# The last two of sixteen tiles of a recommender kernel, back inside the hardware loop

## Chip, cores and metric
One core of a Trainium2 chip. The metric is the device time of one execution in microseconds (us), the median of the runs shown.

## What is computed
A recommender forward pass for 2048 samples, all in float32. A three-layer perceptron turns 13 dense features into a vector of 128; one row of 128 is looked up in each of 26 tables (6250 rows each); all 27 vectors of a sample are multiplied with each other, and the 351 distinct products, behind the perceptron's vector, go through a projection to 512 columns.

```python
h = relu(dense @ W0 + b0); h = relu(h @ W1 + b1); b_mlp_out = h @ W2 + b2
emb = vmap(lambda tbl, idx: tbl[idx])(emb_tables, emb_indices)
T = concatenate([b_mlp_out[:, None, :], transpose(emb, (1, 0, 2))], axis=1)   # B x 27 x 128
Z = einsum('bnd,bmd->bnm', T, T)
combined = concatenate([b_mlp_out, Z[:, row, col]], axis=1)    # row < col: 351 pairs
return combined @ Wp + bp
```

## The kernel before
The batch is cut into 16 tiles of 128 samples. Two tiles, the slots s = 0 and s = 1, make a step, so there are STEPS = 8 steps. Each engine runs its own instruction list and meets the others only through semaphores.

**GpSimd (POOL, L247 to L258).** It fetches the rows of tables 0 to 24 by indirect gathers (in slot 1 all of them but table 23): for each tile 25 (slot 0) or 24 (slot 1) `indirect_dma_start`, each bringing one table's 128 rows into `rows[s]`. It is written out, with no loop, and waits only for the transposes of the tile two before (L250) to have freed the buffer. Over the 16 tiles these are 392 gathers.

**SyncE (SP, L226 to L237)** fetches for slot 1 the rows of one table (BY_ROW, number 23) by 128 small DMAs in a loop of eight rounds.

**The last table (number 25)** is not gathered. Its 6250 rows lie in SBUF as 50 cuts of 125 rows (`hot_table`). VectorE (DVE) compares the index row of a step's 256 samples, `hot_row[:, i]`, with the row numbers of a cut, which gives a 0/1 matrix `hot` (`hot_set`, L499 to L507, five cuts a call, L504), and TensorE (PE) multiplies it with the cut and adds up over the 50 cuts in `hot_ps` (`hot_rows`, L274 to L284, product at L281). Each product is two records in the trace. The 50 products of a step are spread by hand over TensorE's list: 25 of step i + 1 are made ahead during step i (the first three in slot 0 at L343 and L351, then three in each of the groups of slot 1 at L317, and the last two at L345 and L354), the other 25 in slot 0 of their own step (L314).

**A step on TensorE (L306 to L360).** In each slot: seven groups k of up to four tables, each waiting for its gathers (L318) and then transposing the rows (L324) into `trans_ps`; in slot 0 a block of the perceptron (L296 to L303) and five or more products of L281 go before each group. VectorE (L536) and ScalarE (ACT, L420) in turn copy the transposes to `vecT`. Then come 256 small products of the vectors with each other (`gram_ps`, L336), the projection of the perceptron's part (L341), a wait for VectorE's turning of the products (L552) and ScalarE's packing (L439), three transposes of the packed pairs (`pair_ps`, L348), a wait for VectorE's copy to `pairT` (L554), and six projection products into `out_ps` (L358). ScalarE copies the result out (L443) and issues the store (L445).

**The last step.** On TensorE, ScalarE and VectorE the body is a Python function `step(i, more)`. It stands in a hardware loop for steps 0 to 6 and is written out once more, with `more` False, for step 7 (tiles 14 and 15). That copy leaves out what is done ahead for a next step: 25 products on TensorE, seven calls of `hot_set` on VectorE (35 compare instructions), and the copy of the next features on ScalarE (L423).

**The prologue on VectorE (L456 to L527)** makes gather indices, sets `denseT` (L477) and `pairT` (L478) to one, works out `hot_row`, and makes the first seven sets of step 0.

Of the kernel before, what the change touches and what calls it, by code (L numbers as in the profile page):

```python
# [19 lines left out]
def recommender_kernel(nc, dense, indices, w0, b0, w1, b1, w2, b2, tables, wp, bp, out):  # L20
# [6 lines left out]
    P = 128  # L27
    Q = 32
    BATCH, FEATURES = dense.shape
    TABLES, VOCAB, D = tables.shape  # L30
    H0, H1, OUT = w0.shape[1], w1.shape[1], wp.shape[1]
    TILES = BATCH // P
    SLOTS = 2
# [46 lines left out]
    with ctx:  # L80
        def sb(name, shape, dt=fp32):
            return ctx.enter_context(nc.sbuf_tensor(name, shape, dt))
# [23 lines left out]
        hot_raw = sb("hot_raw", [P, BATCH], i32)  # L106
        hot_row = sb("hot_row", [P, STEPS, SLOTS, P])
        hot_table = sb("hot_table", [CUT, CUTS, D])
        hot = sb("hot", [P, RING * SET, SLOTS * P])
        near_raw = hot[0:1, 0:BATCH // (SLOTS * P), :].rearrange("a r c -> a (r c)").bitcast(i32)  # L110
        dense_sb = sb("dense_sb", [P, TILES, FEATURES])
        denseT = sb("denseT", [FEATURES + 1, TILES * P])
        features = sb("features", [FEATURES + 1, SLOTS * P])
# [147 lines left out]
        def _(pe):  # L261
# [43 lines left out]

            def step(i, more):  # L306

                for s in range(SLOTS):
                    for k in range(GROUPS):
                        g = GROUPS * s + k  # L310
                        if s == 0:
                            mlp_block(i, k)
                            if k < SETS - AHEAD:
                                hot_rows(i, (AHEAD + k) * SET, (AHEAD + k + 1) * SET)  # L314
                        elif more:

                            hot_rows(i + 1, BESIDE * (k + 1), min(BESIDE * (k + 2), AHEAD * SET - 2))  # L317
# [23 lines left out]
                    pe.matmul(out_ps[:, :], vecT[s][:, :, 0], wp_mlp[:, :], start=True, stop=False)  # L341
                    if s == 0 and more:
                        hot_rows(i + 1, 0, BESIDE - 1)  # L343
                    elif more:
                        hot_rows(i + 1, AHEAD * SET - 2, AHEAD * SET - 1)  # L345
# [3 lines left out]
                    mm.then_inc(pairs_done, 1)  # L349
                    if s == 0 and more:  # L350
                        hot_rows(i + 1, BESIDE - 1, BESIDE)  # L351
                    elif more:
                        hot_rows(i + 1, AHEAD * SET - 1, AHEAD * SET)
# [6 lines left out]
                    mm.then_inc(projected, 1)  # L360

            with pe.Fori(0, STEPS - 1) as i:
                step(i, True)
            step(STEPS - 1, False)

        @block.scalar
        def _(act):
# [41 lines left out]

            def step(i, more):  # L410
                for s in range(SLOTS):
                    for k in range(GROUPS):
# [3 lines left out]
                        if g % 2:  # L416
# [4 lines left out]
                                           trans_ps[1][:, 0:m, :], ACT.Copy).then_inc(copied_act, 1)  # L421
                        if s == 1 and k == 2 and more:
                            act.activation(features[:, :], denseT[:, bass.ds((i + 1) * (SLOTS * P), SLOTS * P)],  # L423
                                           ACT.Copy).then_inc(features_ready, 1)
                        if s == 0 and k == SETS - AHEAD:

                            act.wait_ge(hot_used, SETS * (i + 1))
                            for z in range(SLOTS):
# [17 lines left out]
                                  out_sb[s][:, :]).then_inc(stored[s], 16)  # L446

            with act.Fori(0, STEPS - 1) as i:
                step(i, True)
            step(STEPS - 1, False)  # L450
            for s in range(SLOTS):
# [3 lines left out]
        def _(dve):  # L455
# [54 lines left out]
            dve.wait_ge(cut_ready, 1)  # L510
            raw = hot_raw[:, :].rearrange("q (p i s) -> q i s p", i=STEPS, s=SLOTS)
            for k, (a, b) in enumerate(((0, 1), (1, 4), (4, STEPS))):
                part = hot_row[:, a:b, :, :]
                under = scratch[:, 0:(b - a) * SLOTS * P].rearrange("q (i s p) -> q i s p", s=SLOTS, p=P)
                dve.tensor_scalar(part, raw[:, a:b, :, :], last_row, floor, ALU.min, ALU.max).then_inc(hot_step, 1)
                dve.wait_ge(hot_step, 3 * k + 1)
                dve.tensor_scalar(under, part, zero, wrap, ALU.is_lt, ALU.mult).then_inc(hot_step, 1)
                dve.wait_ge(hot_step, 3 * k + 2)
                dve.tensor_tensor(part, part, under, ALU.add).then_inc(hot_step, 1)
                dve.wait_ge(hot_step, 3 * k + 3)  # L520
                if k == 0:
                    for q in range(RING):
                        hot_set(0, q)
# [3 lines left out]
            dve.memset(gram_ps[:, :, :], 0.0).then_inc(gram_zeroed, 1)  # L527
            def step(i, more):
                for s in range(SLOTS):
                    for k in range(GROUPS):  # L530
# [10 lines left out]
                        if s == 0 and k <= 2:  # L541
                            hot_set(i, AHEAD + RING + k)
                        if s == 0 and 3 <= k <= 4 and more:
                            hot_set(i + 1, k - 3)
                        if s == 1 and k in (0, 2, 3) and more:
                            hot_set(i + 1, {0: 2, 2: 3, 3: 4}[k])
                        if s == 1 and k == 5 and more:
                            hot_set(i + 1, AHEAD)
# [5 lines left out]
                    dve.tensor_copy(pairT[0:PAIRS, :, :], pair_ps[0:PAIRS, 0:CHUNKS, :]).then_inc(pairs_copied, 1)  # L554
                if more:
                    hot_set(i + 1, AHEAD + 1)

            with dve.Fori(0, STEPS - 1) as i:
                step(i, True)
            step(STEPS - 1, False)  # L560


# [25 lines left out]
```

## Time and profile before

| what | us |
|---|---|
| median of 3 runs (515.98 to 518.05) | 517.83 |
| the profiled execution's own time | 517.87 |
| its span, first to last instruction | 515.8 |
| TensorE busy / VectorE / ScalarE / GpSimd | 436.2 / 220.6 / 119.8 / 373.1 |

The profile is one execution. Engines are PE (TensorE matmul), PEld (its weight loads), DVE (VectorE), ACT (ScalarE), POOL (GpSimd), SP (SyncE); a q behind the name is its instruction queue. "[0.22 <-DVE pairT L554]" means that the engine stood idle for 0.22 us before the row and that the named instruction ended the idle time; "<-issue" means that nothing shown released it. The time outside the span is 517.87 - 515.8 = 2.07 us.

### The profile page before, as it was taken

How to read it: one execution, taken by the hardware profiler on the slowest of the kernel's cores; microseconds unless marked ns; L12 is line 12 of the kernel's file. 1: busy time of each engine (PE TensorE's matmuls, PEld its weight loads, DVE VectorE, ACT ScalarE, POOL GpSimd, SP SyncE). 2: the span in 40 equal slices, each digit the busy share in tenths (PEclk: the TensorE clock that was granted, in tenths of full speed). 3: DMA queues.
4: the chain of work that ended last, by engine and by line, in shares of the span. 5: the costliest groups of instructions: out<-in, count | busy, mean ns of one | idle time of the engine just before them, and what ended most of it. 6: DMA issues, size and time to landing. Idle time of an engine off the chain costs nothing.

```text
span 515.8 us, 15614 instructions
## 1 busy us (share of the span) xinstructions
PE 436.2 (85%) x5728; PEld 320.0 (62%) x5728; DVE 220.6 (43%) x519; ACT 119.8 (23%) x197; POOL 373.1 (72%) x400
## 2 busy tenths in 40 slices
PE   4499795898979989898979889898979886897736
PEld 2378573576756767486756767585757765576333
DVE  7965343263544425263543425453544435251211
ACT  3002221122212322122212322122312322122221
POOL 6777777777777777777777777777777777777730
PEclk9789897999999999899999999999999999999666
DMA  9973343333334343433434343333434333343420
GB/s 239 243 136 53 55 79 52 73 59 52 72 54 73 53 75 54 73 55 53 75 52 77 52 72 56 71 55 57 73 52 75 52 75 52 54 76 55 67 38 22
DMA packets 23330, 36.92 MB, mean 72 GB/s; under 512 B 11824, under 2 KB 13744, under 8 KB 23183
## 3 DMA queue, kind: packets, MB, share of 16 engines
q0 software_dynamic: 12544, 25.72, 33.2%
q1 hardware_dynamic: 5492, 4.84, 4.0%
q10 hardware_dynamic: 5276, 6.13, 3.7%
q8 instruction: 11, 0.18, 0.1%
q14 instruction: 7, 0.06, 0.0%
HBM read 32.45 MB, written 4.19 MB: 71 GB/s over the span
## 4 chain that ended last, share of the span: by engine, by line
PE 38%; POOL 26%; issue 14%; SPq 14%; DVE 3%; ACT 3%; DMA 1%; POOLq 0%; ACTq 0%; DVEq 0%
POOL rows L255 26%; PE hot_ps L281 15%; PE gram_ps L336 7%; SPq L236 6%; PE out_ps L358 6%; PE trans_ps L324 4%; SPq L223 4%; PE mlp_ps L299 3%; PE mlp_ps L296 2%; DVE prod L552 2%; SPq L231 2%; ACT pairs L439 1%; PE pair_ps L348 1%; DVE pairT L554 1%; SPq L216 1%
## 5 line engine op out<-in xcount | busy, mean ns | idle before, releaser
L255 POOL DMA_INDIRECT rows<-in_L_rec_emb_tables_dram,row_idx x392 | 372.2, 950 | 121.5 <-issue 119.0
L281 PE MATMUL hot_ps<-hot,hot_table 125*128 125x256 f32 x800 | 201.8, 391 | 9.0 <-DVE hot L504 9.0
L281 PEld LDWEIGHTS hot_ps<-hot,hot_table 125*128 125x128 f32 x800 | 147.3, 194 | 47.5 <-issue 27.4
L504 DVE TENSOR_SCALAR hot<-hot_row,cut_row 125x256 f32 (+1 forms) x400 | 124.7, 377 | 38.1 <-PE hot_ps L281 35.5
L536 DVE COPY vecT<-trans_ps 128x512 f32<-128x512 f32 (+1 forms) x56 | 59.4, 1061 | 136.1 <-PE trans_ps L324 134.4
L420 ACT ACTIVATE vecT<-trans_ps 128x512 f32<-128x512 f32 (+1 forms) x56 | 60.4, 1079 | 107.1 <-PE trans_ps L324 105.0
L336 PE MATMUL gram_ps<-vecT 128*27 128x27 f32 x4096 | 58.5, 198 | 26.4 <-issue 8.1
L324 PE MATMUL trans_ps<-ident,rows 128*128 128x128 f32 x400 | 63.6, 278 | 15.5 <-DMA rows<-in_L_rec_emb_tables_dram,row_idx 9.4
L336 PEld LDWEIGHTS gram_ps<-vecT 128*27 128x27 f32 x4096 | 48.7, 108 | 40.6 <-issue 23.9
L324 PEld LDWEIGHTS trans_ps<-ident,rows 128*128 128x128 f32 x400 | 51.0, 144 | 28.0 <-issue 11.2
L358 PE MATMUL out_ps<-wp_pair,pairT 117*128 117x512 f32 (+1 forms) x96 | 51.4, 676 | 4.5 <-DVE pairT L554 4.5
L552 DVE STREAM_TRANSPOSE prod<-gram_ps 128x864 f32<-128x864 f32 x16 | 17.3, 1083 | 78.3 <-PE gram_ps L336 78.3
L358 PEld LDWEIGHTS out_ps<-wp_pair,pairT 117*128 117x128 f32 (+1 forms) x96 | 19.0, 212 | 29.1 <-issue 20.5
L299 PE MATMUL mlp_ps<-h,w_sb 128*128 128x256 f32 x128 | 30.3, 379 | 0.0
L401 ACT ACTIVATE h<-mlp_ps 128x256 f32<-128x256 f32 x32 | 12.8, 400 | 68.7 <-PE mlp_ps L296 62.5
L432 ACT ACTIVATE prod<-prod 128x169 f32<-128x169 f32 x16 | 5.5, 345 | 99.6 <-DVE prod L552 99.6
L443 ACT ACTIVATE out_sb<-out_ps 128x512 f32<-128x512 f32 x16 | 9.6, 597 | 74.2 <-PE out_ps L358 74.2
L299 PEld LDWEIGHTS mlp_ps<-h,w_sb 128*128 128x128 f32 x128 | 23.1, 190 | 2.5
L348 PE MATMUL pair_ps<-ident,pairs 128*117 128x128 f32 x48 | 10.1, 323 | 14.8 <-ACT pairs L439 14.8
L296 PE MATMUL mlp_ps<-features,w_sb 14*128 14x256 f32 x64 | 22.2, 426 | 0.0
L341 PE MATMUL out_ps<-wp_mlp,vecT 128*128 128x512 f32 x32 | 22.0, 774 | 0.2
L554 DVE COPY pairT<-pair_ps 117x384 f32<-117x384 f32 x16 | 8.9, 558 | 31.0 <-PE pair_ps L348 31.0
(42 smaller groups left out, 108.3 us busy)
## 6 DMA issues: line engine op xcount, KB each, us to landing
rows<-in_L_rec_emb_tables_dram SPq DMA_DIRECT2D x1024, 0.5 KB
rows<-in_L_rec_emb_tables_dram,row_idx POOLq DMA_INDIRECT x392, 2.5
out_dram<-out_sb ACTq DMA_DIRECT2D x16, 256.0 KB, 2.8
hot_table<-in_L_rec_emb_tables_dram SPq DMA_DIRECT2D x5, 560.0 KB
hot_raw<-in_r_emb_indices_dram ACTq DMA_DIRECT2D x1, 1024.0 KB, 7.0
w_sb<-in_L_rec_W_dram ACTq DMA_DIRECT2D x1, 512.0 KB
wp_pair<-in_L_rec_Wp_dram SPq DMA_DIRECT2D x14, 26.0 KB
hot_table<-in_L_rec_emb_tables_dram SPq DMA_DIRECT2D x5, 65.0 KB
```

Source lines behind the costliest of these rows:

```text
L236: sp.dma_start(rows[ROW_SLOT][first + p:first + p + 1, BY_ROW, :].bitcast(u8), table_bytes[:, bass.ds(start, ROW_BYTES)]).then_inc(near_ga ...
L255: pool.indirect_dma_start(out=rows[s][:, n, :], out_offset=None, in_=table_rows, in_offset=bass.IndirectOffsetOnAxis(ap=row_idx[:, n, t:t ...
L281: mm = pe.matmul(hot_ps[:, 0:SLOTS * P], hot_table[:, c, :], hot[0:CUT, c % (RING * SET), :], start=(c == 0), stop=(c == CUTS - 1))
L296: mm = pe.matmul(dst, w0_sb[:, c * P:(c + 1) * P], features[:, :], start=True, stop=True)
L299: mm = pe.matmul(dst, w1_sb[:, k, (c - K0) * P:(c - K0 + 1) * P], h0[:, k, :], start=(k == 0), stop=(k == K0 - 1))
L324: mm = pe.transpose(trans_ps[g % 2][:, n % GROUP, :], rows[s][:, n, :], ident[:, :])
L336: mm = pe.matmul(gram_ps[Q * j:Q * j + N, g // 16, (g % 16) * N:(g % 16 + 1) * N], v, v, start=True, stop=True)
L358: mm = pe.matmul(out_ps[:, :], pairT[0:k, c, :], wp_pair[0:k, c, :], start=False, stop=(c == CHUNKS - 1))
L420: act.activation(vecT[s][:, :, 1 + GROUP * k:1 + GROUP * k + m].rearrange("d b n -> d n b"), trans_ps[1][:, 0:m, :], ACT.Copy).then_inc(co ...
L504: made = dve.tensor_scalar(hot[0:CUT, (q % RING) * SET + k, :], hot_row[0:CUT, bass.ds(i, 1), :, :].rearrange("q i s p -> q (i s p)"), cut ...
L536: dve.tensor_copy(vecT[s][:, :, 1 + GROUP * k:1 + GROUP * k + m].rearrange("d b n -> d n b"), trans_ps[0][:, 0:m, :]).then_inc(copied_dve, 1)
L552: dve.transpose(prod[:, 0:N, :], src).then_inc(turned, 1)
```

## The change
On TensorE, ScalarE and VectorE the loop runs all eight steps and the written-out copy is gone, with the flag `more`. In step 7 the work for a next pair of tiles, which doesn't exist, is therefore done too. For it `hot_row` gets a ninth entry, set to zero by VectorE in the prologue, and `denseT` two more tiles of columns, filled by the memset of L477 with ones. The sums that come of it are read by nobody. GpSimd's and SyncE's lists are not touched.

```diff
--- before.py
+++ after.py
@@ -104,12 +104,12 @@
         cut_i = sb("cut_i", [P, CUTS], i32)
         cut_row = sb("cut_row", [P, CUTS])
         hot_raw = sb("hot_raw", [P, BATCH], i32)
-        hot_row = sb("hot_row", [P, STEPS, SLOTS, P])
+        hot_row = sb("hot_row", [P, STEPS + 1, SLOTS, P])
         hot_table = sb("hot_table", [CUT, CUTS, D])
         hot = sb("hot", [P, RING * SET, SLOTS * P])
         near_raw = hot[0:1, 0:BATCH // (SLOTS * P), :].rearrange("a r c -> a (r c)").bitcast(i32)
         dense_sb = sb("dense_sb", [P, TILES, FEATURES])
-        denseT = sb("denseT", [FEATURES + 1, TILES * P])
+        denseT = sb("denseT", [FEATURES + 1, (TILES + SLOTS) * P])
         features = sb("features", [FEATURES + 1, SLOTS * P])
         w0_sb = sb("w0_sb", [FEATURES + 1, H0])
         w1_sb = sb("w1_sb", [P, K0, H1])
@@ -303,7 +303,7 @@
                         mm = pe.matmul(dst, w2_sb[:, k, :], h1[:, k, :], start=(k == 0), stop=(k == K1 - 1))
                 mm.then_inc(mlp_done, 1)
-            def step(i, more):
+            with pe.Fori(0, STEPS) as i:
                 for s in range(SLOTS):
                     for k in range(GROUPS):
@@ -312,7 +312,7 @@
                             mlp_block(i, k)
                             if k < SETS - AHEAD:
                                 hot_rows(i, (AHEAD + k) * SET, (AHEAD + k + 1) * SET)
-                        elif more:
+                        else:
                             hot_rows(i + 1, BESIDE * (k + 1), min(BESIDE * (k + 2), AHEAD * SET - 2))
                         pe.wait_ge(gathered[s][k], 16 * len(pool_tables(s, k)) * (i + 1))
@@ -339,17 +339,17 @@
                     pe.wait_ge(out_copied, SLOTS * i + s + 1)
                     pe.wait_ge(wp_loaded, 16 * (2 + len(WP_LOADS)))
                     pe.matmul(out_ps[:, :], vecT[s][:, :, 0], wp_mlp[:, :], start=True, stop=False)
-                    if s == 0 and more:
+                    if s == 0:
                         hot_rows(i + 1, 0, BESIDE - 1)
-                    elif more:
+                    else:
                         hot_rows(i + 1, AHEAD * SET - 2, AHEAD * SET - 1)
                     pe.wait_ge(packed, SLOTS * i + s + 1)
                     for c in range(CHUNKS):
                         mm = pe.transpose(pair_ps[0:PAIRS, c, :], pairs[:, c, :], ident[:, :])
                     mm.then_inc(pairs_done, 1)
-                    if s == 0 and more:
+                    if s == 0:
                         hot_rows(i + 1, BESIDE - 1, BESIDE)
-                    elif more:
+                    else:
                         hot_rows(i + 1, AHEAD * SET - 1, AHEAD * SET)
                     pe.wait_ge(ones_ready, 2)
                     pe.wait_ge(pairs_copied, SLOTS * i + s + 2)
@@ -358,10 +358,6 @@
                         mm = pe.matmul(out_ps[:, :], pairT[0:k, c, :], wp_pair[0:k, c, :],
                                        start=False, stop=(c == CHUNKS - 1))
                     mm.then_inc(projected, 1)
-
-            with pe.Fori(0, STEPS - 1) as i:
-                step(i, True)
-            step(STEPS - 1, False)
         @block.scalar
         def _(act):
@@ -407,7 +403,7 @@
                         act.activation(vecT[s][:, :, 0], src[:, s * P:(s + 1) * P], ACT.Identity,
                                        bias=b2_sb[:, 0:1]).then_inc(mlp_copied, 1)
-            def step(i, more):
+            with act.Fori(0, STEPS) as i:
                 for s in range(SLOTS):
                     for k in range(GROUPS):
                         g = GROUPS * s + k
@@ -419,7 +415,7 @@
                             m = len(group_tables(k))
                             act.activation(vecT[s][:, :, 1 + GROUP * k:1 + GROUP * k + m].rearrange("d b n -> d n b"),
                                            trans_ps[1][:, 0:m, :], ACT.Copy).then_inc(copied_act, 1)
-                        if s == 1 and k == 2 and more:
+                        if s == 1 and k == 2:
                             act.activation(features[:, :], denseT[:, bass.ds((i + 1) * (SLOTS * P), SLOTS * P)],
                                            ACT.Copy).then_inc(features_ready, 1)
                         if s == 0 and k == SETS - AHEAD:
@@ -444,10 +440,6 @@
                     act.wait_ge(out_copied, SLOTS * i + s + 2)
                     act.dma_start(out_rows[bass.ds(SLOTS * i + s, 1), :, :].rearrange("a p n -> (a p) n"),
                                   out_sb[s][:, :]).then_inc(stored[s], 16)
-
-            with act.Fori(0, STEPS - 1) as i:
-                step(i, True)
-            step(STEPS - 1, False)
             for s in range(SLOTS):
                 act.wait_ge(stored[s], 16 * (STEPS + 1))
@@ -509,15 +501,16 @@
             dve.wait_ge(hot_loaded, 16)
             dve.wait_ge(cut_ready, 1)
             raw = hot_raw[:, :].rearrange("q (p i s) -> q i s p", i=STEPS, s=SLOTS)
+            dve.memset(hot_row[:, STEPS, :, :], 0.0).then_inc(hot_step, 1)
             for k, (a, b) in enumerate(((0, 1), (1, 4), (4, STEPS))):
                 part = hot_row[:, a:b, :, :]
                 under = scratch[:, 0:(b - a) * SLOTS * P].rearrange("q (i s p) -> q i s p", s=SLOTS, p=P)
                 dve.tensor_scalar(part, raw[:, a:b, :, :], last_row, floor, ALU.min, ALU.max).then_inc(hot_step, 1)
-                dve.wait_ge(hot_step, 3 * k + 1)
+                dve.wait_ge(hot_step, 3 * k + 2)
                 dve.tensor_scalar(under, part, zero, wrap, ALU.is_lt, ALU.mult).then_inc(hot_step, 1)
-                dve.wait_ge(hot_step, 3 * k + 2)
+                dve.wait_ge(hot_step, 3 * k + 3)
                 dve.tensor_tensor(part, part, under, ALU.add).then_inc(hot_step, 1)
-                dve.wait_ge(hot_step, 3 * k + 3)
+                dve.wait_ge(hot_step, 3 * k + 4)
                 if k == 0:
                     for q in range(RING):
                         hot_set(0, q)
@@ -525,7 +518,7 @@
             for q in range(RING, AHEAD + RING):
                 hot_set(0, q)
             dve.memset(gram_ps[:, :, :], 0.0).then_inc(gram_zeroed, 1)
-            def step(i, more):
+            with dve.Fori(0, STEPS) as i:
                 for s in range(SLOTS):
                     for k in range(GROUPS):
                         g = GROUPS * s + k
@@ -540,11 +533,11 @@
                             dve.sem_inc(near_free, 1)
                         if s == 0 and k <= 2:
                             hot_set(i, AHEAD + RING + k)
-                        if s == 0 and 3 <= k <= 4 and more:
+                        if s == 0 and 3 <= k <= 4:
                             hot_set(i + 1, k - 3)
-                        if s == 1 and k in (0, 2, 3) and more:
+                        if s == 1 and k in (0, 2, 3):
                             hot_set(i + 1, {0: 2, 2: 3, 3: 4}[k])
-                        if s == 1 and k == 5 and more:
+                        if s == 1 and k == 5:
                             hot_set(i + 1, AHEAD)
                     dve.wait_ge(gram_done, SLOTS * i + s + 1)
                     src = bass.AP(tensor=gram_ps[:, :, :].tensor, offset=gram_ps[:, :, :].offset,
@@ -552,12 +545,7 @@
                     dve.transpose(prod[:, 0:N, :], src).then_inc(turned, 1)
                     dve.wait_ge(pairs_done, SLOTS * i + s + 1)
                     dve.tensor_copy(pairT[0:PAIRS, :, :], pair_ps[0:PAIRS, 0:CHUNKS, :]).then_inc(pairs_copied, 1)
-                if more:
-                    hot_set(i + 1, AHEAD + 1)
-
-            with dve.Fori(0, STEPS - 1) as i:
-                step(i, True)
-            step(STEPS - 1, False)
+                hot_set(i + 1, AHEAD + 1)
 
 # ---- launch: one core; inputs and outputs as the reference has them ----
```

## Rows read from the trace of the kernel before
**Rows 1.** The page: granted TensorE clock in 40 slices, tenths of full speed.
```profile
PEclk9789897999999999899999999999999999999666
```
**Rows 2.** Groups of instructions on POOL, and the timeline's row of its last gather.
```profile
L255 POOL DMA_INDIRECT rows<-in_L_rec_emb_tables_dram,row_idx x392 | 372.2, 950 | 121.5 <-issue 119.0 <-DVE row_idx L475 2.3 <-PE trans_ps L324 0.3
...
494.28 0.94 POOL L255 DMA_INDIRECT rows<-in_L_rec_emb_tables_dram,row_idx  x1 [0.30 <-issue]
```
**Rows 3.** Timeline of PE, tile 15: start, duration, engine, line, tile, count, idle before.
```profile
496.46 1.33 PE L324 MATMUL trans_ps<-ident,rows 128*128 128x128 f32 x5 [3.13 <-DMA rows<-in_L_rec_emb_tables_dram,row_idx]
499.04 1.90 PE L336 MATMUL gram_ps<-vecT 128*27 128x27 f32 x144 [1.24 <-DVE vecT L536]
502.60 1.52 PE L336 MATMUL gram_ps<-vecT 128*27 128x27 f32 x112 [1.66 <-issue]
...
506.54 0.99 PE L348 MATMUL pair_ps<-ident,pairs 128*117 128x128 f32 x3 [0.41 <-ACT pairs L439]
508.27 4.38 PE L358 MATMUL out_ps<-wp_pair,pairT 117*128 117x512 f32 x6 [0.74 <-DVE pairT L554]
```
**Rows 4.** Timeline of ACT's queue: the stores of tile 13 and of tile 15.
```profile
450.13 0.34 ACTq L445 DMA_DIRECT2D out_dram<-out_sb  x1
...
513.31 0.35 ACTq L445 DMA_DIRECT2D out_dram<-out_sb  x1
```
**Rows 5.** DMA queues, stretch 499 to 503 us: packets, MB, share of 16 engines.
```profile
q8 instruction: 1, 0.02, 1.8%
```
**Rows 6.** Busy time of PE in stretches: length, busy (instructions), granted clock, DMA share, GB/s.
```profile
499.00:504.00 5.00, 3.30 (x256) 0.50 0.03 7
...
442.80:446.40 3.60, 2.64 (x11) 1.00 0.26 51
```
**Rows 7.** Timeline of PE, tile 13, the last odd tile inside the loop.
```profile
435.32 0.65 PE L324 MATMUL trans_ps<-ident,rows 128*128 128x128 f32 x4 [1.98 <-DMA rows<-in_L_rec_emb_tables_dram,row_idx]
...
437.02 0.42 PE L324 MATMUL trans_ps<-ident,rows 128*128 128x128 f32 x1
438.05 2.58 PE L336 MATMUL gram_ps<-vecT 128*27 128x27 f32 x169 [0.61 <-ACT vecT L420]
...
445.26 0.59 PE L348 MATMUL pair_ps<-ident,pairs 128*117 128x128 f32 x3 [0.84 <-ACT pairs L439]
...
446.50 2.85 PE L358 MATMUL out_ps<-wp_pair,pairT 117*128 117x512 f32 x6 [0.22 <-DVE pairT L554]
```
**Rows 8.** Timeline of PE, tiles 5, 9 and 11, also inside the loop.
```profile
202.23 3.70 PE L336 MATMUL gram_ps<-vecT 128*27 128x27 f32 x225 [0.61 <-ACT vecT L420]
...
210.99 4.54 PE L358 MATMUL out_ps<-wp_pair,pairT 117*128 117x512 f32 x6 [0.22 <-DVE pairT L554]
...
318.59 1.97 PE L336 MATMUL gram_ps<-vecT 128*27 128x27 f32 x142 [0.60 <-ACT vecT L420]
...
326.91 2.85 PE L358 MATMUL out_ps<-wp_pair,pairT 117*128 117x512 f32 x6 [0.22 <-DVE pairT L554]
...
374.19 0.65 PE L324 MATMUL trans_ps<-ident,rows 128*128 128x128 f32 x4 [0.61 <-DMA rows<-in_L_rec_emb_tables_dram,row_idx]
...
376.42 3.40 PE L336 MATMUL gram_ps<-vecT 128*27 128x27 f32 x209 [0.60 <-ACT vecT L420]
```
**Rows 9.** Timeline of DVE: one call of hot_set beside tile 13's projection.
```profile
446.36 1.54 DVE L504 TENSOR_SCALAR hot<-hot_row,cut_row 125x256 f32 x5
```
**Rows 10.** DVE's memset of pairT (groups by form), and PE's wait in tile 1 (timeline).
```profile
L478 DVE MEMSET pairT<- 128x384 f32 x1 | 0.4, 378 | 0.0
...
84.50 1.11 PE L324 MATMUL trans_ps<-ident,rows 128*128 128x128 f32 x4 [4.78 <-DMA rows<-in_L_rec_emb_tables_dram]
```
**Rows 11.** POOL's gathers: one of the prologue, then grouped over 425 to 449 and 470 to 495 us.
```profile
7.81 1.52 POOL L255 DMA_INDIRECT rows<-in_L_rec_emb_tables_dram,row_idx  x1 [0.30 <-issue]
...
L255 POOL DMA_INDIRECT rows<-in_L_rec_emb_tables_dram,row_idx x20 | 18.9, 947 | 6.1 <-issue 6.1
...
L255 POOL DMA_INDIRECT rows<-in_L_rec_emb_tables_dram,row_idx x21 | 19.8, 943 | 6.4 <-issue 6.4
```

## The prediction
> **What bounds the kernel now.** The first view is the groups of instructions on POOL. GpSimd makes 392 gathers of 0.95 us with a gap of 0.30 us before each; that gap is 119.0 of its 121.5 us of idle time; it waits for TensorE 0.3 us in all, which is no more than the gap itself [rows 2]. So GpSimd runs at its own pace, (372.2 + 119.0) / 392 = 1.25 us a gather, from the prologue to the last gather at 494.28 us, and nothing that TensorE, VectorE or ScalarE do in the loop holds it back. TensorE is busier by the share of busy time, but a busy TensorE is not what sets the end: in tile 13 it stands idle for 1.98 us and in tile 15 for 3.13 us until a gather lands [rows 3, 7]. By then it has caught up.
>
> The second view is TensorE's timeline after the last gathers. The rows that group 5 of tile 15 needs land at 496.46 us, and table 24, the last gather, is there when the fifth of the five transposes wants it [rows 3]. The end is therefore that landing and what must follow it for one tile: transposes, vector products, turning and packing, pair transposes, projection, copy, store. This tail, from 496.46 us to the end of the projection at 508.27 + 4.38 = 512.65 us, takes 16.19 us. The store is issued at 513.31 us and the span ends 2.49 us later [rows 4]. The change touches the tail, and it can save time only there or at GpSimd.
>
> Two things in the tail are unlike the same stretch of the tiles in the loop. One is a stop of 1.66 us in the middle of the vector products, with no releaser ("issue"); in that stretch the DMA engines carry one packet of an instruction queue, 0.02 MB [rows 3, 5]. The written-out copy is code that TensorE has not run before, and it is loaded as it goes. The other is the clock: it is 0.50 of full speed (1.2 GHz) while tile 15's vector products run and 1.00 (2.4 GHz) behind tile 13's [rows 6], and the last slices of the page stand at 6 tenths [rows 1]. TensorE had been waiting for gathers before it fell, with nothing to fill the waits. The six projection products take 4.38 us in the tail and 2.85 us in tile 13 [rows 3, 7].
>
> **The change, part by part.** The best estimate of tile 15 in the loop is tile 13 in the loop, which also waits for its gathers. Since the two tiles differ by 49 gathers of GpSimd, 49 x 1.25 us = 61.2 us, and 435.32 + 61.2 = 496.5 us is the landing seen in tile 15, the comparison is of like with like. I go through it from the landing.
>
> 1. Landing to the first vector product. Before: 499.04 - 496.46 = 2.58 us. In the loop two products of the hot table stand between group 5 and the last transpose: 438.05 - 435.32 = 2.73 us [rows 3, 7]. Cost: +0.15 us. In tile 11 the same takes 376.42 - 374.19 = 2.23 us [rows 8]; that is the other bound, -0.35 us. I take tile 13, whose wait before it is the nearer one. The last gather's rows are needed at 437.02 - 435.32 = 1.70 us behind the landing, later than before, so it is not a new wait.
> 2. First vector product to the pair transposes. Before 506.54 - 499.04 = 7.50 us with the stop of 1.66 us; in the loop 445.26 - 438.05 = 7.21 us. Saving 0.29 us. The stop goes, but most of it comes back: the loop's vector products are spread over a longer time (many short issue gaps) and ScalarE's and VectorE's work behind them is the same. The one product put in before the pair transposes costs nothing, since TensorE still waits 0.84 us for ScalarE's packing behind it; without that cover it would cost some 0.6 us.
> 3. Pair transposes to projection. 508.27 - 506.54 = 1.73 us before, 446.50 - 445.26 = 1.24 us in the loop. Saving 0.49 us: the transposes run at the full clock. The product put in here lies beside VectorE's copy, and TensorE still waits 0.22 us behind it.
> 4. The projection: 4.38 us to 2.85 us, saving 1.53 us.
> 5. From its end to the store's issue: 513.31 - 512.65 = 0.66 us before; in the loop 450.13 - 449.35 = 0.78 us [rows 4, 7]. Cost +0.12 us. What follows, 2.49 us, stays; ScalarE's and TensorE's way out of the loop lies beside it. If new code had to be loaded there, a stop like the 1.66 us would still be inside the 2.49 us.
>
> Sum: +0.15 - 0.29 - 0.49 - 1.53 + 0.12 = -2.04 us.
>
> The other 21 products on TensorE lie before the landing: three in slot 0, where nothing waits for tile 14, and the rest in slot 1, before transposes for which TensorE waits 1.98 us in tile 13 even with the same products in front of them [rows 7]. Cost 0. If TensorE were not early, each would cost about 0.4 us. VectorE's 35 compares are seven sets of about 1.54 us; the last one runs beside the projection (446.36 to 447.90 us, with the projection ending at 449.35 us) and nobody waits for it [rows 7, 9]. ScalarE's extra copy of features is one instruction in slot 1, before the landing: 0.
>
> The prologue. VectorE's memset of the new entry has 256 columns and that of `denseT` grows by 256; at 378 ns for 384 columns this is 0.25 us each, 0.5 us together [rows 10]. It delays `denseT`, the hot sets and so TensorE's step 0, but not the gather indices, which are made before. TensorE waits 4.78 us in tile 1 for SyncE's row DMAs, which don't depend on it, and swallows the 0.5 us there. On GpSimd, bounds: at most one gather stretched as the one of the prologue beside VectorE's work, 1.52 - 0.95 = 0.57 us [rows 11]; at least nothing. I take nothing, as the mean of all 392 gathers, 950 ns, leaves room for few such ones [rows 2], and keep 0.57 us for the range.
>
> Beside VectorE's compares in the loop GpSimd's gathers take 947 ns, and in the last stretch, which has none, 943 ns [rows 11]; the 30 compares that newly fall before 495 us would so cost some 24 x 4 ns = 0.1 us, which I leave in the range. The Trainium skill (SBUF — State Buffer, "The 'DVE blocks DMA' trap (SWDGE)") says that VectorE in a two-port mode keeps GpSimd from writing the descriptors of its DMAs; by that rule these compares could stretch the gathers, and it is taken up as a rival below.
>
> So the profiled execution's 517.87 us becomes 517.87 - 2.04 = **515.8 us**. The median of the runs, 517.83 us, is the same within 0.04 us, so nothing is to be converted.
>
> **Rivals.** *(a) The clock falls again at the projection.* In tile 5, inside the loop and with all the filling products, the projection took 4.54 us, and the way from the first vector product to its end was 215.53 - 202.23 = 13.30 us, where tile 9 took 329.76 - 318.59 = 11.17 us [rows 8]. With 2.73 us before it the tail is 16.03 us, 0.16 us less than now; with the 0.12 us: 517.8 us, no change. For it: tile 15 waits for gathers, as it did before its clock fell. Against it: tile 13 waits likewise and its projection runs at full speed.
>
> *(b) More is saved.* 2.23 us and then 11.17 us, the best of tiles 11 and 9, make 13.40 us instead of 16.19 us: with the 0.12 us, -2.67 us, 515.2 us. For it: two of the values were seen. Against: not in one tile that waited for its gathers.
>
> *(c) Slower: the compares hold up GpSimd.* GpSimd is the bound, so what it loses comes out whole at the end. Its place is step 7, 455 to 495 us, with 30 new compares of 1.54 / 5 = 0.31 us. If each kept GpSimd waiting for its whole length it would be 9.2 us: 515.8 + 9.2 = 525.0 us. It turns the sign once more than 2.04 us of the 9.2 us are lost. This is what the rule named above would do here. Against it stand the 947 ns beside the same compares in the loop [rows 11]; for it only the longer gathers of the prologue.
>
> *(d) The change doesn't do what it says to the code loading:* TensorE still stops in tile 15, because the loop's body is loaded anew each time. Then 1.66 us come on top of tile 13's times: 517.5 us. Against it: tile 13's 7.21 us, at the pace of the other tiles in the loop, leave no room for a stop of that length on top of tile 15's own 7.50 - 1.66 us plus its short gaps.
>
> **How the numbers follow.** A measurement of this kernel tells about 0.5% from no change, that is 2.6 us, or a time below 515.24 us or above 520.4 us. Chances: the forecast, 515.3 to 516.8 us, 0.58; (a) 0.15; (b) 0.17, which with the runs' own spread (515.98 to 518.05 us before) may pass the bound; (c) 0.03; (d) 0.03; something unseen 0.04. Faster by over 0.5%: (b) and a part of the forecast's spread, 0.25. Slower: (c) and half of the unseen, 0.05. Within: 0.70. The range takes in (b), less a little for the spread of the runs, and reaches up to nearly (a), where the bounds of 0.57 and 0.1 us on GpSimd also lie: 514.6 to 517.6 us.
>
> **What would show each step.** In the profile after, GpSimd's last gather should start within 0.6 us of 494.28 us. TensorE should stand idle before group 5 of tile 15 and start it near 496.5 us; its projection there should take 2.85 us and end near 510.5 us; no issue gap over 1 us should stand in tile 15's vector products, and no packet of the instruction queue in 499 to 503 us; the last slices of the clock should be near 9 tenths. The forecast is wrong if a gather in step 7 takes over 1 us as a rule, if the projection of tile 15 takes over 4 us, or if the end comes later than 3.3 us behind the projection's end, which would be the way out of the loop.

## The result and the profile after

The changed kernel takes 514.06 us (median of 8 runs, 513.09 to 514.59), the kernel before 517.94 us (8 runs beside them, 515.98 to 519.79): ratio 0.9932, 95% interval 0.9908 to 0.9955. The change saves 3.9 us. That figure hangs on a mixture: the kernel before falls in two groups of times, and of its 65 timed runs here 26 took 515.5 to 516.9 us (median 515.9) and 39 took 517.5 to 519.8 us (median 518.7). Against the first group the gain is 1.8 us, against the second 4.7 us. Forecast were 515.8 us and a range of 514.6 to 517.6 us: the sign was right, the gain by the medians nearly twice the forecast's 2.04 us. The profiled execution after took 513.29 us, its span is 511.4 us.

TensorE's timeline in tile 15, beside [rows 3]:
```profile
497.13 0.65 PE L324 MATMUL trans_ps<-ident,rows 128*128 128x128 f32 x4 [2.06 <-DMA rows<-in_L_rec_emb_tables_dram,row_idx]
...
499.36 2.33 PE L336 MATMUL gram_ps<-vecT 128*27 128x27 f32 x256 [0.60 <-ACT vecT L416]
501.62 1.23 PE L341 MATMUL out_ps<-wp_mlp,vecT 128*128 128x512 f32 x2
...
504.08 0.59 PE L348 MATMUL pair_ps<-ident,pairs 128*117 128x128 f32 x3 [0.80 <-ACT pairs L435]
...
505.32 2.84 PE L358 MATMUL out_ps<-wp_pair,pairT 117*128 117x512 f32 x6 [0.22 <-DVE pairT L547]
```
The store on ACT's queue (beside [rows 4]) and GpSimd's last gather (beside [rows 2]):
```profile
508.95 0.34 ACTq L441 DMA_DIRECT2D out_dram<-out_sb  x1
```
```profile
494.76 0.94 POOL L255 DMA_INDIRECT rows<-in_L_rec_emb_tables_dram,row_idx  x1 [0.30 <-issue]
```
The 256 vector products stand in one row, with no stop, and the next product starts 2.26 us behind the first. Piece by piece, in us:

| piece of tile 15 | before | after | change | forecast |
|---|---|---|---|---|
| last landing of group 5, at | 496.46 | 497.13 | +0.67 | 0 |
| to the first vector product | 2.58 | 2.23 | -0.35 | +0.15 |
| to the pair transposes | 7.50 | 4.72 | -2.78 | -0.29 |
| to the projection | 1.73 | 1.24 | -0.49 | -0.49 |
| projection | 4.38 | 2.84 | -1.54 | -1.53 |
| to the store's issue | 0.66 | 0.79 | +0.13 | +0.12 |
| to the end of the span | 2.49 | 2.45 | -0.04 | 0 |
| sum (spans 515.8 and 511.4) | | | -4.40 | -2.04 |

One row carries the miss. The page's clock, its instruction queue's packets, then the stretch of the vector products (columns as in [rows 6], with each engine's own busy time):
```profile
PEclk9799898899999999999999999999999999999999
```
```profile
q8 instruction: 6, 0.10, 0.1%
```
```profile
499.40:501.60 2.20, 2.20 (x256) 2.18 (x256) 0.78 (x3) 0.00 (x0) 0.00 (x0) 1.00 0.00 0
```
The last slices stand at 9 tenths (6 before, [rows 1]); the instruction queue q8, which is taken to be TensorE's, as its packets lie at TensorE's stops, carries 6 packets instead of 11, and in tile 15's vector products GpSimd and the DMA engines do nothing at all.

In tile 13 of the same profile, also in the loop and at full clock, the same products take 442.70 - 438.00 = 4.70 us, with gathers beside them. (In the kernel before they took 4.70 us in tile 13 too, there at a clock of 0.82.)
```profile
438.00 2.33 PE L336 MATMUL gram_ps<-vecT 128*27 128x27 f32 x146 [0.60 <-ACT vecT L416]
...
442.70 1.23 PE L341 MATMUL out_ps<-wp_mlp,vecT 128*128 128x512 f32 x2
```
```profile
438.00:442.70 4.70, 3.93 (x257) 3.15 (x257) 0.85 (x4) 0.00 (x0) 3.48 (x5) 1.00 0.40 53
```

### The profile page after: what moved, and what is told of

Its sections match the earlier page's. It is cut to its first block, busy times and chain, and to the rows that moved or that the text cites. A ratio compares the mean times of both kernels' runs of the same rounds, so it can differ in the third digit from the quotient of the medians.

```text
span 511.4 us, 15824 instructions
## 1 busy us (share of the span) xinstructions
PE 437.6 (86%) x5778; PEld 324.3 (63%) x5778; DVE 229.5 (45%) x555; ACT 119.9 (23%) x198; POOL 373.6 (73%) x400
## 4 chain that ended last, share of the span: by engine, by line
PE 33%; POOL 31%; issue 15%; SPq 14%; ACT 3%; DVE 3%; DMA 1%; POOLq 0%; ACTq 0%; DVEq 0%
POOL rows L255 31%; PE hot_ps L281 14%; SPq L236 6%; PE gram_ps L336 6%; PE out_ps L358 4%; SPq L223 4%; PE trans_ps L324 4%; PE mlp_ps L299 2%; PE mlp_ps L296 2%; SPq L231 2%; DVE prod L545 1%; ACT pairs L435 1%; PE pair_ps L348 1%; DVE pairT L547 1%; SPq L216 1%
## 5 line engine op out<-in xcount | busy, mean ns | idle before, releaser
L281 PE MATMUL hot_ps<-hot,hot_table 125*128 125x256 f32 x850 | 213.9, 390 | 8.5 <-DVE hot L496 8.4
L281 PEld LDWEIGHTS hot_ps<-hot,hot_table 125*128 125x128 f32 x850 | 156.1, 194 | 49.0 <-issue 28.6
L496 DVE TENSOR_SCALAR hot<-hot_row,cut_row 125x256 f32 (+1 forms) x435 | 134.2, 373 | 39.8 <-PE hot_ps L281 38.5
L358 PE MATMUL out_ps<-wp_pair,pairT 117*128 117x512 f32 (+1 forms) x96 | 45.5, 610 | 3.3 <-DVE pairT L547 3.2
L358 PEld LDWEIGHTS out_ps<-wp_pair,pairT 117*128 117x128 f32 (+1 forms) x96 | 17.0, 190 | 25.1 <-issue 15.3
```

Source lines behind the costliest of these rows:

```text
L281: mm = pe.matmul(hot_ps[:, 0:SLOTS * P], hot_table[:, c, :], hot[0:CUT, c % (RING * SET), :], start=(c == 0), stop=(c == CUTS - 1))
L358: mm = pe.matmul(out_ps[:, :], pairT[0:k, c, :], wp_pair[0:k, c, :], start=False, stop=(c == CHUNKS - 1))
L496: made = dve.tensor_scalar(hot[0:CUT, (q % RING) * SET + k, :], hot_row[0:CUT, bass.ds(i, 1), :, :].rearrange("q i s p -> q (i s p)"), cut ...
```

## The experiments

**The theory:** GpSimd's gathers, while they run, slow the 256 vector products. In tile 15 they have ended, so the products take about half the time that they take in the tiles before, once the code is there and the clock is up. **The rivals:** tile 15 is quick because it is last; because of other traffic or other work of GpSimd; or it is all the clock's doing.

**The changed kernel once more.** No edit.

> The changed kernel itself, on the same chip as the next three. It should take 513 to 514.6 us, with tile 15's vector products in 2.2 to 2.4 us again and its projection in 2.85 us; if those two vary from run to run, the explanation by the end of the gathers falls.

513.76 us (7 runs, 512.42 to 514.38), ratio to the kernel before 0.993 (0.9904 to 0.9957). Tile 15's vector products took 502.09 - 499.81 = 2.28 us, the projection 2.85 us. GpSimd's last gather started at 493.94 us. The quick products repeat.

**More gathers behind the last.**
```diff
...
+            for n in range(8):
+                pool.indirect_dma_start(out=rows[0][:, n, :], ..., in_=table_rows,
+                    in_offset=bass.IndirectOffsetOnAxis(ap=row_idx[:, n, TILES - 1:TILES], axis=0),
+                ).then_inc(extra, 16)
+            pool.wait_ge(extra, 16 * 8)
```


> The changed kernel, with eight more gathers on GpSimd behind tile 15's last, into tile 14's buffer, which nobody reads any more. Theory A (the gathers running beside them slow TensorE's 256 vector products; in tile 15 they stop, so those take 2.26 us instead of 4.0 to 4.7): tile 15's vector products take 4.0 to 4.7 us, the projection still 2.85 us, and the span grows by about 2 us, to 513.4 us. Rival B (tile 15 is quick for another reason, such as what TensorE's list holds or the end of the loop): 2.2 to 2.4 us as before, span about 511.5 us.

515.28 us (10 runs), ratio 0.9966 (0.9947 to 0.9985): by the ratios half of the gain is gone. The products took 502.46 - 498.73 = 3.73 us, the projection 2.85 us. The clock was only 0.71 over 498.7 to 502.5 us, so this alone doesn't part gathers and clock. A second execution:

> The run with eight more gathers once more. Its first profile had 3.73 us in tile 15, but the clock was at 0.71 in that stretch, so a part of it may be the clock's. If this execution has clock 1.00 there: 3.5 us or more if it is the gathers, under 2.8 us if it was the clock.

Now 504.70 - 500.61 = 4.09 us, 516.37 us in all. The clock was 0.90, not the 1.00 that the expectation asked for, but higher than in the first execution, and the products took longer:
```profile
500.61 4.16 PE L346 MATMUL gram_ps<-vecT 128*27 128x27 f32 x256 [0.60 <-ACT vecT L426]
504.70 1.23 PE L351 MATMUL out_ps<-wp_mlp,vecT 128*128 128x512 f32 x2
```

**A pause in the gathers, two tiles earlier.** This run tells place and clock from gathers.
```diff
+                    if t == TILES - 2 and n == 2:
+                        pool.wait_ge(gram_done, TILES - 2)
                     pool.indirect_dma_start(
```


> The changed kernel, in which GpSimd stops before the third gather of tile 14 until tile 13's vector products are done. In tile 13 they took 4.70 us in the profile after, at clock 1.00, with gathers beside them. Theory A (the gathers slow them): 2.3 to 2.6 us in tile 13 now, as only SyncE's small row DMAs are left beside them, still at clock 1.00; tiles 12 and 14, with gathers, keep 3.9 to 4.6 us. Rival (tile 15 is quick because it is the last, or because SyncE's row DMAs are gone there): tile 13 stays at 4.2 us or more. GpSimd loses some 5 us, so the end comes as much later.

Tile 13 in TensorE's timeline, the gather that ends the pause, and the stretch:
```profile
437.85 2.33 PE L338 MATMUL gram_ps<-vecT 128*27 128x27 f32 x256 [0.60 <-ACT vecT L418]
440.11 1.23 PE L343 MATMUL out_ps<-wp_mlp,vecT 128*128 128x512 f32 x2
```
```profile
440.46 0.94 POOL L257 DMA_INDIRECT rows<-in_L_rec_emb_tables_dram,row_idx  x1 [3.64 <-PE gram_ps L338]
```
```profile
437.50:440.00 2.50, 2.15 (x256) 2.18 (x256) 1.18 (x5) 0.20 (x1) 0.00 (x0) 1.00 0.16 27
```
2.26 us instead of 4.70 us, at clock 1.00 as in the profile after, in a tile that isn't the last, and with SyncE's row DMAs still beside it (27 GB/s). Tiles 12 and 14 of the same execution, with gathers, took 4.45 and 3.85 us at clock 1.00. It is one execution, but its two kinds of tile differ in nothing else that shows: the last tile's place and the clock are out. GpSimd lost 3.3 us and the whole took 516.5 us.

**What of a gather does it?** Three kernels put something else beside tile 15's products: DMAs from SyncE's queue, memsets on GpSimd, and gathers of one element a row.
```diff
+            sp.wait_ge(transposed, GROUPS * (TILES - 1) + 6)
+            for n in range(12):
+                sp.dma_start(rows[0][:, n, :], tables[n, 0:P, :]).then_inc(extra, 16)
...
```


> The changed kernel, with twelve DMAs of 128 rows of 512 bytes issued by SyncE from the time that group 5 of tile 15 is transposed, GpSimd idle. Theory A1 (it is the DMA traffic into SBUF that slows the vector products): 3.5 to 4.7 us. Theory A2 (it is GpSimd's own work on the gathers): 2.2 to 2.5 us.


```diff
+            pool.wait_ge(transposed, GROUPS * (TILES - 1) + 6)
+            for n in range(16):
+                pool.memset(rows[0][:, n, :], 0.0).then_inc(extra, 1)
...
```


> The changed kernel, with sixteen memsets of 128x128 on GpSimd from the same moment and no DMA. Theory A1 (traffic) and a version of A2 in which only the making of descriptors counts: vector products of tile 15 in 2.2 to 2.5 us. Theory A2 in the form that any work of GpSimd on SBUF slows TensorE: 3.5 us or more.

The third is the run with more gathers, changed in one line:
```diff
-                    out=rows[0][:, n, :], out_offset=None, in_=table_rows,
+                    out=rows[0][:, n, 0:1], out_offset=None, in_=table_rows,
```


> The changed kernel with eight more gathers behind the last, as in the run with full gathers, but each brings 4 bytes a row instead of 512. If it is GpSimd's making of descriptors that slows the vector products, they take about 3.7 us in tile 15, as with full gathers. If it is the bytes landing in SBUF, they take 2.3 to 2.6 us.

The first rows of the vector products of these three, in that order:
```profile
500.42 2.56 PE L341 MATMUL gram_ps<-vecT 128*27 128x27 f32 x256 [0.60 <-ACT vecT L421]
```
```profile
498.46 2.33 PE L341 MATMUL gram_ps<-vecT 128*27 128x27 f32 x256 [0.60 <-ACT vecT L421]
```
```profile
499.43 3.98 PE L346 MATMUL gram_ps<-vecT 128*27 128x27 f32 x256 [0.60 <-ACT vecT L426]
```
Plain DMAs that moved 131 GB/s at clock 0.83: 2.49 us to the next product, and the clock is enough to explain the 0.2 us more. Memsets: 2.25 us, no effect, though they ran from 496.94 for 3.11 us and so covered only the first 1.6 us of the products. Gathers of 4 bytes a row, with almost no bytes moved: 3.91 us at clock 0.74, as much as full ones. What a clock this low costs without gathers is seen in tile 15 of a kernel further down (the loop with nearly no filling), where GpSimd is idle:
```profile
500.74:503.49 2.75, 2.75 (x257) 0.69 0.00 0
```
2.75 us at clock 0.69, against 3.73 us at 0.71 and 3.91 us at 0.74 beside gathers: some 1 us of these is the gathers'. So it is something in the issuing of a gather by GpSimd and its queue, not the bytes; each of the three kinds was profiled once. By which path it reaches TensorE isn't shown.

**Filling without the loop.** From the kernel before: the written-out copy stays, but with the work for a next pair.
```diff
             with pe.Fori(0, STEPS - 1) as i:
                 step(i, True)
-            step(STEPS - 1, False)
+            step(STEPS - 1, True)
```
(the same for ScalarE and VectorE, with the ninth entry of `hot_row` and the longer `denseT`).

> The kernel before, with step 7 still written out, but with the products and compares for a next pair in it: code loading stays, the filling is there. If the clock is kept by the filling: PE clock near 1.0 in tile 15, projection 2.85 us, and one stop of about 1.7 us in tile 15's vector products or just before; the time lies some 1 to 2 us above the changed kernel's 514.1 us and 2 to 3 us below the kernel before, 515 to 516 us. Rival (the clock falls because of the stops for code, not for want of filling): clock at 0.5 in tile 15 and projection over 4 us, time as before, 517.9 us.

518.11 us (10 runs), ratio 0.9999 (0.997 to 1.0027): nothing gained. The profiled execution took 517.85 us; three of the ten runs lie at 515.2 to 515.8 us, and of those there is no profile. TensorE in tile 15:
```profile
498.48 0.99 PE L336 MATMUL gram_ps<-vecT 128*27 128x27 f32 x96 [0.60 <-ACT vecT L420]
501.73 1.68 PE L336 MATMUL gram_ps<-vecT 128*27 128x27 f32 x128 [2.25 <-issue]
505.73 0.59 PE L336 MATMUL gram_ps<-vecT 128*27 128x27 f32 x32 [2.33 <-issue]
506.25 2.08 PE L341 MATMUL out_ps<-wp_mlp,vecT 128*128 128x512 f32 x2
...
510.06 2.81 PE L358 MATMUL out_ps<-wp_pair,pairT 117*128 117x512 f32 x6 [0.31 <-DVE pairT L555]
```
```profile
496.00:499.00 3.00, 2.15 (x71) 1.00 0.01 3
499.00:504.00 5.00, 2.15 (x184) 0.78 0.03 7
501.50:502.00 0.50, 0.27 (x27) 0.83 0.00 0
502.00:502.50 0.50, 0.50 (x61) 0.50 0.00 0
504.00:508.00 4.00, 2.27 (x34) 0.50 0.00 0
508.00:512.70 4.70, 4.39 (x14) 0.93 0.01 3
```
The filling does keep the clock over the waits (1.00 up to 499 us), and the projection takes 2.81 us; but tile 15 now has two stops for code, of 2.25 and 2.33 us. The clock falls to 0.50 at the end of the first of them, before 502 us, and the second runs at 0.50. The vector products reach over 506.25 - 498.48 = 7.77 us instead of 5.01 us.

**The loop with nearly no filling.** The changed kernel without nine of the products made ahead, so that the sums for table 25 leave out nine of their fifty cuts.
```diff
...
+                    if bare and 12 <= c < 23 and c % SET < SET - 1:
+                        continue
...
```


> The changed kernel without nine of the products made ahead in slot 1 (cuts 12, 13, 15 to 18 and 20 to 22), in every step, so that the sums for table 25 leave out nine of fifty cuts. TensorE's waits in tile 15 are almost bare, with its code already loaded. If the filling keeps the clock: it falls to 0.5 in tile 15's tail, the projection takes over 4 us and the vector products about 3.4 us, as in the kernel before, and the tail is 2 to 3 us longer than in the changed kernel, less 0.9 us for the two products gone before the last transpose. Rival (only the stops for code let the clock fall): clock 1.00, vector products 2.26 us, projection 2.85 us, and the end 0.6 to 0.9 us earlier than in the changed kernel.

513.70 us (8 runs, 512.85 to 515.13), ratio 0.9923 (0.9899 to 0.9948): no slower than the changed kernel's 514.06 us. Neither expectation held whole. TensorE and its clock:
```profile
500.74 2.82 PE L338 MATMUL gram_ps<-vecT 128*27 128x27 f32 x256 [1.04 <-DVE vecT L531]
503.49 1.23 PE L343 MATMUL out_ps<-wp_mlp,vecT 128*128 128x512 f32 x2
...
507.19 2.84 PE L360 MATMUL out_ps<-wp_pair,pairT 117*128 117x512 f32 x6 [0.22 <-DVE pairT L549]
```
```profile
496.00:499.00 3.00, 0.63 (x3) 0.50 0.24 44
499.00:504.00 5.00, 3.96 (x261) 0.66 0.00 0
504.00:508.00 4.00, 2.99 (x11) 1.00 0.00 0
```
The clock falls in the bare waits of 3.89 and 3.13 us, as it did before the change. But with no stop in the vector products it is back at 1.00 for the projection, and the fall costs 2.75 - 2.26 = 0.49 us in the products. The two products gone before the last transpose give nothing back here: at the low clock, from the landing to the first vector product, it takes 500.74 - 498.37 = 2.37 us, in the changed kernel 2.23 us. So in this profile, of the slowest of the eight runs (515.13 us), the tail is some 0.6 us longer; why the median is none the worse isn't shown.

**Where the kernel before loses its time.** Two more executions of it, since its runs fall in two groups.

> The kernel before, for another profile: its 36 timed runs beside the last two calls fall in two groups, 515.6 to 516.4 us and 517.5 to 519.6 us, with nothing between. The profile shown ahead of the prediction, 517.87 us, is one of the upper group. Theory: the groups differ in TensorE's clock in tile 15 (projection 4.4 or 2.85 us, 1.5 us apart) or in the number of stops for code in tile 15 (1.7 to 2.3 us each); one execution of the lower group shows which. Rival: they differ in GpSimd's last gather, which should then start 2 us earlier.

> The same once more, as about every second execution falls in either group.

518.36 us and 515.78 us, one of each group. Tile 15 in the first:
```profile
499.56 1.90 PE L336 MATMUL gram_ps<-vecT 128*27 128x27 f32 x144 [1.24 <-DVE vecT L536]
502.85 1.53 PE L336 MATMUL gram_ps<-vecT 128*27 128x27 f32 x112 [1.39 <-issue]
...
508.52 4.62 PE L358 MATMUL out_ps<-wp_pair,pairT 117*128 117x512 f32 x6 [0.74 <-DVE pairT L554]
```
and in the second:
```profile
499.19 1.90 PE L336 MATMUL gram_ps<-vecT 128*27 128x27 f32 x144 [1.24 <-DVE vecT L536]
502.48 1.53 PE L336 MATMUL gram_ps<-vecT 128*27 128x27 f32 x112 [1.39 <-issue]
...
507.74 2.81 PE L358 MATMUL out_ps<-wp_pair,pairT 117*128 117x512 f32 x6 [0.74 <-DVE pairT L554]
```
Both have a stop of 1.39 us and the same slow products. Of the 2.6 us between the spans, 4.62 - 2.81 = 1.81 us are the projection and 0.41 us the pair transposes ahead of it; the last 0.37 us are the start of the vector products. In one the clock is back in time (0.78 over 504 to 508 us and 0.99 behind), in the other not (0.50 and 0.56). The number of stops is the same, and GpSimd's last gather starts at 494.79 and 494.42 us, so these don't part the groups, as far as one new profile of each can say.

**The memset.** It is moved from the start of `hot_row`'s work to behind the prologue's last `hot_set`.

> The changed kernel with the memset of the ninth entry moved behind the prologue's hot sets, off the start of VectorE's prologue. If that memset is what put GpSimd's last gather 0.48 us later (494.76 us instead of 494.28 us), it starts at 494.3 us and the time falls by 0.5 us. Rival: the prologue's gathers vary from run to run whatever stands on VectorE, and the last one starts anywhere from 493.8 to 494.9 us.

513.52 us (8 runs), ratio 0.9931 (0.9907 to 0.9955), as with the memset early. The last gather started at 494.59 us. Over the profiles of the changed kernel and its variants it starts anywhere from 493.77 to 495.75 us (the run with the pause left out), so the 0.48 us are within that variation, and nothing ties them to the memset.

**Two tries at a better placing.** In the first, four products before each of groups 0 to 4:

> The changed kernel with the products made ahead in slot 1 placed four before each of the groups 0 to 4 instead of three before each of the groups 0 to 5 and two before group 6. No product stands then between group 5 and the last transpose, nor in the wait before group 5. Theory 'place': the last transpose starts some 0.5 to 0.9 us earlier and the whole is 0.5 to 0.9 us faster (513.3 us) with the clock kept. Theory 'clock needs the filling': the wait of over 3 us before group 5 is bare now, the clock falls to 0.5 around 496 us, and the projection of tile 15 takes over 4 us: 1 us slower than the changed kernel or more.

533.50 us (6 runs), ratio 1.0301 (1.0266 to 1.0336). Neither expectation: `hot` holds ten cuts, and the products now ask for VectorE's sets before they are made. TensorE waits 27.7 us in 18 places for them and becomes the bound:
```profile
PE hot_ps L281 <- DVE hot L496: 27.7, 18, 4.0
```
In the second, 3, 3, 3, 4, 4, 3 and none before the last group:

> The changed kernel with the products ahead in slot 1 spread 3, 3, 3, 4, 4, 3, 0 over the groups instead of 3, 3, 3, 3, 3, 3, 2, so that none stands before the last transpose and VectorE's sets are in time (the earlier attempt, four in each, made TensorE wait for them in every step). From the landing of group 5 to the first vector product 1.4 to 1.7 us instead of 2.23 us, if table 24 has landed by then; 0.5 to 0.9 us off the time, 513.2 us. Rival: TensorE waits for VectorE's sets again and falls behind GpSimd, over 516 us.

513.94 us (12 runs), ratio 0.994 (0.9916 to 0.9965), no different from the changed kernel. The five last transposes now run in one, but the vector products then wait 1.15 us for VectorE's copy of group 5: 499.27 - 497.36 = 1.91 us from the landing instead of 2.23 us.

## Why the prediction fell short

**What bounds the kernel** was right. GpSimd kept its pace (its last gather in the profile after within 0.5 us of before), and the change works in the tail behind it. The landing came 0.67 us later in this one profile; that hid as much of the gain in the tail.

**Step 2 is the one that failed:** "The stop goes, but most of it comes back: the loop's vector products are spread over a longer time". It took tile 13's 7.21 us for tile 15; it was 4.72 us, 2.49 us less. The comparison "of like with like" was not one: tile 13's vector products run beside gathers, tile 15's do not. The run with the pause shows that this alone is worth 4.70 - 2.26 = 2.44 us. The reading of tile 13's 7.21 us as the body's own pace, spread by "many short issue gaps", took the gathers' cost for the loop's. The rows before the prediction held a hint: tile 15's products took 1.90 + 1.52 = 3.42 us outside the stop at half clock [rows 3], less than any looped tile at full clock (the least there is 3.68 us, in tile 6). A thing that is faster at half the clock has something else off its back, and that was read past.

**Step 1** was set at +0.15 us from tile 13; the other bound, tile 11's 2.23 us, is what came (-0.35 us). Tile 13's longer way was its clock: 0.68 over that way, 1.00 in tile 11. A term mis-sized by 0.5 us within its bounds.

**Steps 3, 4 and 5** came to 0.01 us each. But behind step 4 the reason was only half right. The text put the low clock down to waits with nothing to fill them. They do start it; but in the loop the clock is back before the projection even without most of the filling, and written out with the filling it falls at a stop for code (and is back before the projection, which takes 2.81 us). What the kernel before pays for at the projection is then probably waits and a stop together; one profile of each kernel suggests that and doesn't show it. In 26 of its 65 runs it seems not to pay even that: there, by the one profile of them, the projection takes 2.81 us. So the 1.53 us of step 4 are right for the profile that the forecast started from, and luck has a part in that. The profile that was shown is of the dearer group, and agreement with the median of three runs was no sign that there was only one kind.

**Terms set at nothing:** the other products, the 35 compares and the copy of features cost nothing that shows; TensorE still stood idle 2.06 us before group 5 with them. Over 455 to 495 us GpSimd's gathers took 945 ns beside the new compares:
```profile
L255 POOL DMA_INDIRECT rows<-in_L_rec_emb_tables_dram,row_idx x33 | 31.2, 945 | 10.1 <-issue 10.1
```
So rival (c) is out. The rule of the Trainium skill (SBUF — State Buffer, "The 'DVE blocks DMA' trap (SWDGE)"), by which VectorE in a two-port mode keeps GpSimd from writing descriptors, doesn't show with compares of this form: 945 ns a gather beside them. Whether they run in such a mode no run here tells. Rival (a) didn't come: the projection took 2.84 or 2.85 us in both profiles of the changed kernel. Rival (b), more saved, named the right side with the wrong mechanism and was still 1.7 us short of the profiled execution's 4.40 us. Rival (d) is out: no stop in tile 15.

**The code.** With step 7 written out q8 brings 11 packets of code, with the loop 6, and none of those behind 95 us, when the first step is at its end. With 12 packets, the written-out and filled kernel has one stop more in tile 15 and no gain left. The Trainium skill (Advanced Engine Details and Errata, "ISA Cache") gives TensorE 128 KB for instructions in lines of 16 KB, 256 instructions. By it a step of some 1,450 instructions (5,778 product records and as many weight loads, over eight steps) fills six of eight lines and stays loaded once it has run; this is an estimate from the page's figures. The trace agrees: 6 packets of 0.10 MB in all.

## What to carry to other kernels

A written-out copy of a loop body cost its loading here just where nothing covers it, in the tail; work on nothing, in code that was already loaded, was cheaper than leaving it out in new code. When a stage is forecast from the same stage of another iteration, ask what ran beside it there: here what was beside it was half of its time. If the runs of a kernel fall in two groups, take a profile of each before a term is sized from one.

## What the hardware showed that was not expected

GpSimd's gathers slow a run of small matrix products on TensorE: 256 records of 27 columns take 2.26 to 2.28 us without gathers beside them, at clock 0.98 to 1.00 (tile 15 of both profiles of the changed kernel, tiles 13 and 15 of the run with the pause), and 3.7 to 4.7 us with them, in tiles 2 to 13 of the profiles before and after. Plain DMAs of over twice the rate from SyncE's queue hardly do (2.49 us at clock 0.83), memsets on GpSimd don't where they lie beside them, gathers of 4 bytes a row do (3.91 us at clock 0.74). Products of 512 columns aren't touched: the projection takes 2.85 us with gathers and 2.84 us without. Open is through what the gather's issue reaches TensorE. A pause of GpSimd for the products isn't worth it, as GpSimd is the bound: it cost 3.3 us of its time for 2.4 us of TensorE's, in the one execution.
